# Bias of 24 experts' first layer: a one-row product on TensorE in place of a transfer to all partitions

## The edit

The biases of all 24 experts are loaded once, 48 KB into one partition. For each tile, a second product, of a resident row of 128 ones with the expert's row of 512 biases, is accumulated into the same PSUM bank as the first. VectorE's addition becomes a copy. The load of an expert has two transfers left, and TensorE waits for the resident biases once, ahead of its loop.

```diff
-        w1 = [sb(f"w1{i}", [P, FF]) for i in range(N)]; b1 = [sb(f"b1{i}", [P, FF]) for i in range(N)]
+        w1 = [sb(f"w1{i}", [P, FF]) for i in range(N)]; b1 = sb("b1", [1, E, FF])
...
+        b1_loaded = sem("b1_loaded")
...
             sp.dma_start(ids[:, :], ids_dram).then_inc(ids_loaded, 16)
+            sp.dma_start(b1[:, :, :], b1_dram.unsqueeze(0)).then_inc(b1_loaded, 16)
...
-                sp.dma_start(b1[n][:, :], b1_dram[bass.ds(e, 1), :].to_broadcast([P, FF])).then_inc(loaded[n], 16)
...
-                        last = dve.tensor_tensor(hid[n][:, q, :], hid_bank[n % 2 * Q + q][:, :], b1[n][:, :], ALU.add)
+                        last = dve.tensor_copy(hid[n][:, q, :], hid_bank[n % 2 * Q + q][:, :])
...
-                pe.wait_ge(loaded[n], 48 * (i + 1))
+                pe.wait_ge(loaded[n], 32 * (i + 1))
...
                     pe.matmul(hid_bank[n % 2 * Q + q][:, :], xT[n % 2][:, q * P:(q + 1) * P], w1[n][:, :],
-                              start=True, stop=True).then_inc(hid_ready, 1)
-
+                              start=True, stop=False)
+                    pe.matmul(hid_bank[n % 2 * Q + q][:, :], net.ones_row[:, :], b1[:, bass.ds(i * N + n, 1), :],
+                              start=False, stop=True).then_inc(hid_ready, 1)
+
+            pe.wait_ge(b1_loaded, 16)
```

## The program it belongs to

```python
E = 24
b, seq, d_in, d_hid = (4, 256, 128, 512)
'W1': normal(ks[1], (E, d_in, d_hid)) * s
'b1': zeros((E, d_hid))

def moe_apply(x, combine, dispatch, W, b):
    disp = jnp.einsum('sec,sd->ecd', dispatch, x)
    h = jnp.einsum('ecd,edf->ecf', disp, W) + b[:, None, :]
    return jnp.einsum('sec,ecf->sf', combine, h)
```

## Where the time went without the edit

| what | value |
|---|---|
| median of three runs | 3502.0 us (3500.31 to 3511.04) |
| the profiled execution's own time | 3505.23 us |
| its span in the trace | 3503.2 us |
| granted TensorE clock, mean over the span | 0.808 |
| the block of the change, from its first to the next block's first DMA issue | 1343.1 to 1500.6 us |
| busy over the whole span | PE 68%, DVE 48%, ACT 32%, POOL 33% |

### One profiled run, no edit

The page is one execution under the profiler, slowest core; times in us unless marked ns, Lnnn a source line. Parts: engine busy times, 40 slices in busy tenths (PEclk is TensorE's granted clock), DMA queues, the critical chain, the costliest instruction groups (busy, mean ns, idle before and its releaser), DMA issues. The chain is left out here.

```text
span 3503.2 us, 44460 instructions
## 1 busy us (share of the span) xinstructions
PE 2380.1 (68%) x15390; PEld 1712.8 (49%) x15390; DVE 1690.8 (48%) x4312; ACT 1120.2 (32%) x1915; POOL 1172.4 (33%) x1012
## 2 busy tenths in 40 slices
PE   6869999989999403502630677623815986776998
PEld 4657777756777401202630344422613764455775
DVE  7963323226655521365025565420114659993554
ACT  4644444424445100022210222201302444553332
POOL 3420000002222156276555322233053326773222
PEclk9989999999999656855875666556967997887999
DMA  1010000000000114765731000002211000000000
GB/s 36 6 49 1 1 0 0 1 25 4 4 4 1 61 32 137 250 217 186 217 98 41 1 0 0 1 28 70 89 45 29 7 5 1 1 1 28 0 0 25
DMA packets 73105, 148.78 MB, mean 42 GB/s; under 512 B 20787, under 2 KB 36123, under 8 KB 71591
## 3 DMA queue, kind: packets, MB, share of 16 engines
q1 hardware_dynamic: 50548, 90.51, 7.8%
q0 software_dynamic: 22400, 56.23, 5.5%
HBM read 95.69 MB, written 51.45 MB: 42 GB/s over the span
## 5 line engine op out<-in xcount | busy, mean ns | idle before, releaser
L1465 PEld LDWEIGHTS banks<-L0f_w,L0f_hT 128*128 128x128 f32 x2048 | 238.0, 192 | 27.9 <-issue 27.0
L1465 PE MATMUL banks<-L0f_w,L0f_hT 128*128 128x128 f32 x2048 | 239.6, 275 | 0.0
L1456 PE MATMUL banks<-L0f_xT,L0f_w 128*128 128x512 f32 x512 | 237.9, 611 | 0.0
L1476 ACT ACTIVATE L0f_hT<-banks,L0f_b 128x512 f32<-128x512 f32 x256 | 173.7, 687 | 184.1 <-PE banks L1456 181.2
L1487 DVE SCALAR_TENSOR_TENSOR L0f_acc<-banks,L0f_gates,L0f_acc 128x128 f32<-128x128 f32 x224 | 63.0, 344 | 288.8 <-PE banks L1465 287.6
L238 POOL TENSOR_TENSOR L1x_soft<-L1x_soft,L1x_rinv 128x616 f32<-128x616 f32 x64 | 77.9, 1217 | 280.7 <-DVE L1x_rinv L187 280.7
L2481 PE MATMUL banks<-ident,L1o_hid 128*128 128x128 f32 x288 | 43.8, 313 | 181.4 <-DMA L1o_hid<-mixed,L1o_who 181.4
L1399 POOL TENSOR_TENSOR L0f_rstd<-L0f_rstd,minus_half 128x4 f32<-128x4 f32 x16 | 16.1, 1008 | 410.4 <-DVE L0f_rstd L1338 410.4
L1456 PEld LDWEIGHTS banks<-L0f_xT,L0f_w 128*128 128x128 f32 x512 | 96.0, 196 | 101.0 <-issue 100.7
L596 POOL TENSOR_TENSOR L3s_soft<-L3s_soft,L3s_rinv 128x2048 f32<-128x2048 f32 x32 | 115.5, 3610 | 82.0 <-DVE L3s_rinv L528 82.0
L1465 PEld LDWEIGHTS banks<-L3f_w,L3f_hT 128*128 128x128 f32 x1024 | 127.2, 196 | 30.8 <-issue 30.0
(11 more groups left out here) (477 smaller groups left out, 6176.0 us busy)
## 6 DMA issues: line engine op xcount, KB each, us to landing
hidden<-L1h_hid SPq DMA_DIRECT2D x24, 768.0 KB
mixed<-L1m_out SPq DMA_DIRECT2D x32, 256.0 KB
L1h_w<-in_L1f_w SPq DMA_DIRECT2D x24, 256.0 KB
L1h_b<-in_L1f_b SPq DMA_DIRECT2D x24, 256.0 KB
L1o_w<-in_L1f_w SPq DMA_DIRECT2D x24, 256.0 KB
slots<-L1f_zeros SPq DMA_DIRECT2D x4, 1152.0 KB
L1h_rows<-slots SPq DMA_DIRECT2D x24, 192.0 KB
rows<-L1o_y SPq DMA_DIRECT2D x24, 192.0 KB, 1.9
```

The source lines that it names most:

```text
L1456: pe.matmul(hid_bank[n % 4][:, :], w1[:, e, c * P:(c + 1) * P], xT[par][:, :], start=True, stop=True).then_inc(hid_ready, 1)
L1465: last = pe.matmul(y_bank[e % 2][:, b * P:(b + 1) * P], hT[e % 2][:, c, b * P:(b + 1) * P], w2[:, e, c, :], start=(c == 0), stop=(c == FC ...
L1476: act.activation(hT[e % 2][:, c, :], hid_bank[n % 4][:, :], func, bias=b1[:, n:n + 1]).then_inc(hid_out, 1)
```

## On the chip

Change in run time: +4.2%.

The kernel after takes 3649.61 us (median of 8 runs, 3645.19 to 3662.93) against 3504.44 us for the kernel before, run beside it: 1.042 times as long, 95% interval 1.0405 to 1.0434. That is 145 us slower; the prediction said 3517 us, 15 slower than before, and no more than 3533 us.

A forecast was written before the change was run, and what follows sets the result against it. Prediction: transfers bound both parts before, PE the second after. Fourteen experts at 5.5 us make 77 us, ending the block at 1519 against 1500.6 us: 18 us slower, 3 given back; 3517 us, range 3498 to 3533.

The forecast's parts named there:

- second part: Rest of the block, behind GpSimd's transfers: fifteen experts in 62.5 us, DMA engines 92% busy, taken as bound by bytes.
- transposes and doubled products: In the block, PE's cost per expert with the second product: 5.5 us, above the 4.2 us that transfers need.
- a clock that stays higher: In the block, PE's clock, together with a better-fed first part, would give back 3 us of the 18 us loss.
- first part: Block while GpSimd writes transfers: nine experts in 95 us, bound by slow landing; lighter loads bring about ten by 1438 us.
- One row costs as long as 128: In the block's products, one row streams 512 columns as slowly as 128, so an expert costs PE 5.5 us.
- TensorE becomes the bound in place of transfers: In the block's second part, PE at 5.5 us an expert exceeds the 4.2 us that transfers need.
- The transfer's worth: In the block's second part, 256 KB of an expert's 1472 KB off the queues, 17%, saves up to 11 us.
- VectorE's copy costs what its addition did: In the block, VectorE's copy replacing the addition should cost the same and stay hidden.

## Afterwards

### Why the prediction was wrong

**The main cause: one-row products between full ones keep TensorE at its low clock.** The block was 154 us longer (157.5 to 311.8 us). With the same number of products and columns, but 128 rows in the second one too, it took 197.4 us at a clock of 0.98 in its second part; with one row it took 311.8 us at 0.51. Neither the data nor the address did it: one row of real weights at a fixed address took 314.3 us at 0.52, and 128 rows of zeros 199.0 us at 1.00. And with the same work in another order, an expert's three one-row products behind its three full ones, the block took 241.1 us at 0.72 in its second part. The Trainium skill, TensorE: Matmul & The Clock Gate, section Why this matters for your kernels, has it that keeping TensorE busy continuously brings the full clock. This trace differs and decides: TensorE was busy 62.50 of 62.50 us at a clock of 0.50. By that rule, with the doubled work, the block would have come out near the run with 128 rows.

**What stays open in it.** Between one row and 128 a weight load isn't hidden, which takes about 0.3 of the 2.00 us from one product to the next. No run had one-row products without any such gaps, or the gaps without one-row products. So it isn't excluded that the gaps help to keep the clock low. Two readings speak against the gaps as the cause. Earlier in the kernel before, from 100 to 170 us, TensorE was busy only 55.87 of 70.00 us, with idle pieces of up to 2.1 us, at a clock of 0.98. And with the one-row products put together, the loads inside a group were hidden, and the clock still fell behind it. The stationary operand of every one-row product was a row of ones; another wasn't tried.

**The trace of the kernel before had a hint.** In its last mixture of experts the same idiom adds the bias of the gate, with products of 8 columns, 128 rows and one row in turn:

```profile
3265.75 1.88 PE L1456 MATMUL banks<-L3f_xT,L3f_w 128*128 128x512 f32 x4
...
3271.36 0.38 PE L1436 MATMUL banks<-L3f_bg,ones_row 1*128 1x8 f32 x2
3271.68 3.40 PE L1456 MATMUL banks<-L3f_xT,L3f_w 128*128 128x512 f32 x4
...
3276.97 1.88 PE L1456 MATMUL banks<-L3f_xT,L3f_w 128*128 128x512 f32 x4
```

TensorE was busy all through them (2.45 of 2.45 us from 3269.25 us, clock 1.00), and yet the four instructions of 512 columns behind them took 3.40 us in place of 1.88, at a clock of 0.56. The same happened behind the stretches before and after that one (3.16 and 3.66 us). Here the few columns may count as much as the single row; the trace doesn't part them.

**The step that failed.** The prediction priced an expert's transposes and doubled products at 5.5 us, from rows at the high clock, and added that "a clock that stays higher" would give something back. It measured 12.55 us an expert (1350.02 to 1362.57 us for one of them), with the clock at its low level. Two terms were wrong in it. At the low clock two instructions of 512 columns start 1.71 us after the two before them, and three transposes take 0.69 us from start to start; six products and the transposes make 10.95 us. The 1.71 us stand in the run with 128 rows of zeros, before its clock rose:

```profile
1349.16 1.92 PE L2263 MATMUL banks<-L1h_w,L1h_xT 128*128 128x512 f32 x2
1350.87 1.91 PE L2265 MATMUL banks<-L1h_nil,ident 128*128 128x512 f32 x2
```

The other 1.6 us are the weight loads that aren't hidden between one row and 128, where products start 2.00 us apart; the prediction had no term for them.

**The sum.** Of the 154 us, 40 are the 197.4 us of doubled full-row products over 157.5. The other 114 belong to the single row: 24 experts times 1.6 us make 38 us of weight loads laid bare, and the remaining 76 us are the clock. This split is worked out, not measured by a run, and the slower products also fill idle time that the faster kernels have in the first part. Moving the one-row products of an expert behind its full ones left the same work, but two changes of row number in place of six, and a higher clock: the block fell by 71 us.

**One row costs as long as 128: right, at equal clock.** Six instructions took 2.84 us with one row and 2.74 with 128, at the high clock. The Trainium skill, same page and section, says that a product on 32 rows takes as long as on 128; here one row shows the same.

**TensorE becomes the bound in place of transfers: right** for the second part. It was the bound in the first part too, and each expert cost it over twice what was reckoned. VectorE waited 245 us for the one-row product, and the DMA engines fell from 92% to 34% busy in the same window.

**The transfer's worth: oversized.** It was put at up to 11 us from the bytes. With the transfer gone and no second product the block was 4.05 us shorter (ratio of the kernel 0.9973, interval 0.9961 to 0.9986). Behind the 25th of its 72 tiles it gained 7.2 us; ahead of it, while GpSimd wrote its transfers, it lost 3.1.

**The first part: misread as bound by slow transfers.** Nine experts were to become about ten by 1438 us. Without the second product it was eight (24 tiles), in the kernel after seven (21), with 128 rows in both five (15), with TensorE busy only 45.6 of the 95 us. The handing over between engines is late in this stretch, not the bytes. The trace of the kernel before already shows it:

```profile
1407.81 0.55 PE L2254 MATMUL banks<-ident,L1h_rows 128*128 128x128 f32 x3 [1.08 <-DMA L1h_b<-in_L1f_b]
1428.30 0.48 ACT L2236 COPY L1h_xT<-banks 128x384 f32<-128x384 f32 x1 [26.19 <-remote]
1428.83 4.55 PE L2262 MATMUL banks<-L1h_w,L1h_xT 128*128 128x512 f32 x6 [20.48 <-issue]
```

The transposes of two experts, of which the first line is the second's, start only when the loads have landed; they were done by 1408.4 us. ScalarE copied those of the first expert at 1428.3 us, and TensorE stood idle for 20.5 us. The waits of TensorE that the profile puts down to a landing were 1.2 us at most, once the part was under way. In the run with zeros TensorE waited 26.4 us in the same way. With nine experts through by 1438 us, as before, the other fifteen at 5.5 us would by estimate have ended the block near 1525 us, within the predicted range; with the late handing over, even the doubled products at the high clock made the kernel 31 us slower, the edge of that range. That GpSimd's transfers cause the lateness is only argued, from its end with theirs (last start 1433.2 us in the kernel before); a run without them wasn't made.

**VectorE's copy costs what its addition did: right**, 691 and 690 ns.

### What to carry to other kernels

Adding a bias by a product of one row isn't free on TensorE even where the engine looks idle: it costs the columns of a full product, and interleaved with full products it held the clock of all of them at half here (0.51). Before pricing a new product from rows at the high clock, ask what share of TensorE's time will be products of few rows and in what order they stand, and look in the trace at hand for what full products cost right behind such ones. If they are needed, put them together: three and three in place of one by one were worth 71 of 312 us here. Measure the two halves of such an exchange apart, for the saved transfer was worth 4 us and the product cost 158.

### What the runs showed of the hardware that was not expected

- With TensorE busy 299.00 of 299.00 us by the profile, every second product having one row, the granted clock was 0.51. With three full-row and three one-row products in turn, it rose during the full-row ones and fell behind the one-row ones: the same six instructions took 2.74 us and, begun behind one-row products, 4.54 us. 96 rows in every second product did no harm (0.99). Nothing between 1 and 96 rows was run. The kernel after had one short stretch at the high clock, 1605 to 1609 us, which isn't explained.
- The weight load is hidden between 128 and 128 or 96 rows (products 0.86 us apart at the high clock), and not between 128 rows and one (1.05 us at the high clock, 2.00 in place of 1.71 at the low). The length of a load at the high clock hardly depends on rows, 0.18 us for one row and 0.19 for 128. The Trainium skill, TensorE: Matmul & The Clock Gate, section Part 2: What happens when you issue a matmul, says that its columns set it and that the number of rows doesn't matter; on the rows the trace agrees, and all loads compared here had 128 columns.
- While GpSimd issued indirect transfers, VectorE and ScalarE began copies 20 and 26 us after TensorE had finished what they needed (with 128 rows of zeros in the second product: copies at 1392.6 and 1398.9 us, TensorE's work done by 1372.3 and 1373.0). The cause stays open.
